# The gate biases of a recurrence: bias columns of ScalarE's activations in place of a bf16 product of TensorE

**Profiler page.** The page is one execution under the profiler, slowest core; times in us unless marked ns, Lnnn a source line. Parts: engine busy times, 40 slices in busy tenths (PEclk is TensorE's granted clock), DMA queues, the critical chain, the costliest instruction groups (busy, mean ns, idle before and its releaser), DMA issues.

```text
span 685.0 us, 19839 instructions; the slowest of 8 cores (675.4 to 685.0 us)
## 1 busy us (share of the span) xinstructions
PE 543.7 (79%) x8516; PEld 341.7 (50%) x8516; DVE 443.2 (65%) x958; ACT 321.3 (47%) x698; POOL 211.1 (31%) x317
## 2 busy tenths in 40 slices
PE   0079997746988899979888998999789879897257
PEld 0068886632455673435466533646653353674142
DVE  0757776542726784868768666876876687684544
ACT  0055553346473367763335685614569560444100
POOL 0124554300444341152324307214340711453100
PEclk9999999756985799989979999898999999799659
DMA  8200001010500100520110023200000420100021
GB/s 221 88 4 4 5 5 48 31 56 0 122 1 1 33 3 2 111 53 21 32 33 3 2 47 77 63 19 16 2 3 15 109 62 0 33 3 3 0 61 32
DMA packets 10024, 24.40 MB, mean 36 GB/s; under 512 B 2360, under 2 KB 5584, under 8 KB 8912
## 3 DMA queue, kind: packets, MB, share of 16 engines
q1 hardware_dynamic: 8400, 21.57, 12.9%
q10 hardware_dynamic: 1536, 1.55, 0.9%
HBM read 6.87 MB, written 3.67 MB: 15 GB/s over the span
## 4 chain that ended last, share of the span: by engine, by line
PE 58%; DVE 21%; ACT 10%; issue 5%; POOL 2%; ACTq 2%; DMA 1%; POOLq 0%; DVEq 0%
PE ps L427 12%; PE ps L514 7%; PE ps L694 6%; DVE sb_work L1316 5%; PE ps L706 4%; PE ps L617 4%; PE ps L536 4%; PE ps L509 3%; PE ps L601 3%; PE ps L715 2%; PE ps L681 2%; PE ps L459 2%; DVE sb_work L1106 2%; DVE sb_work L1194 2%; DVE sb_work L1100 1%
## 5 line engine op out<-in xcount | busy, mean ns | idle before, releaser
L984 ACT ACTIVATE sb_work<-ps 128x512 f32<-128x512 f32 x128 | 67.2, 600 | 73.7 <-PE ps L706 63.4
L427 PE MATMUL ps<-sb_work 64*64 64x36 f32 (+31 forms) x3024 | 89.8, 256 | 11.0 <-issue 10.3
L1316 DVE TENSOR_TENSOR sb_work<-sb_work,ps 128x512 f32<-128x512 f32 x128 | 80.1, 682 | 19.6 <-PE ps L694 18.4
L427 PEld LDWEIGHTS ps<-sb_work 64*64 64x64 f32 x3024 | 78.6, 146 | 16.6 <-issue 11.3
L1443 POOL TENSOR_TENSOR sb_work<-sb_work 128x256 f32<-128x256 f32 x64 | 45.8, 726 | 111.0 <-DVE sb_work L1334 110.9
L1392 POOL TENSOR_TENSOR sb_work<-sb_work,sb_hdelta 128x512 bf16<-128x512 f32 x32 | 37.3, 1201 | 111.6 <-DVE sb_work L1161 111.6
L694 PE MATMUL ps<-sb_work 32*128 32x128 f32 x256 | 52.6, 332 | 17.3 <-DVE sb_work L1316 15.5
L1427 POOL TENSOR_TENSOR sb_work<-sb_work 128x256 f32<-128x256 f32 x64 | 45.5, 733 | 46.4 <-DVE sb_work L1194 46.4
L514 PE MATMUL ps<-sb_work,sb_wc 128*128 128x512 f32 x128 | 57.3, 597 | 0.0
L694 PEld LDWEIGHTS ps<-sb_work 32*128 32x128 f32 x256 | 38.9, 215 | 31.2 <-DVE sb_work L1316 19.1
L1264 DVE TENSOR_TENSOR sb_work<-sb_work,ps 128x512 f32<-128x512 f32 x64 | 41.1, 684 | 19.4 <-PE ps L601 19.4
(11 more groups left out here) (173 smaller groups left out, 1078.1 us busy)
## 6 DMA issues: line engine op xcount, KB each, us to landing
sb_work<-sb_work SPq DMA_DIRECT2D x48, 256.0 KB, 4.7
out<-sb_work SPq DMA_DIRECT2D x8, 256.0 KB, 3.2
sb_work<-t_scratch SPq DMA_DIRECT2D x3, 512.0 KB, 3.6
sb_work<-in_x SPq DMA_DIRECT2D x4, 256.0 KB, 7.5
sb_work<-in_x ACTq DMA_DIRECT2D x4, 256.0 KB, 6.6
t_scratch<-sb_work SPq DMA_DIRECT2D x1, 768.0 KB, 5.8
sb_reset<-in_reset SPq DMA_DIRECT2D x1, 512.0 KB, 7.4
sb_work<-in_share_of SPq DMA_DIRECT2D x1, 512.0 KB, 6.9
```

Of the source, the lines that this page charges most:

```text
L427: ins = mm(to, w, rhs[rows], start=start, stop=stop, skip_group_check=True, tile_position=(C * h, C * (h ^ GATE_AT[g][3])))
L984: do(LMS[k % 2][:, q, :, :], ps[:, q, :].rearrange("p (h t) -> p h t", h=HEADS), ACT.Exp, bias=0.0).then_inc(exp_done.sem, 1)
L1316: tt(LM[:, q, :, :], LM[:, q, :, :], ps[:, 4, Q * q:Q * q + Q].unsqueeze(1).to_broadcast([P, HEADS, Q]), ALU.mult).then_inc(m_done.sem, 1)
```

**Starting point.**

| | before |
|---|---|
| time, median of 3 | 689.55 us (688.67 to 690.82) |
| the profiled execution | 686.8 us, its span 685.0 us on the slowest core (cores 675.4 to 685.0 us) |
| busy share of the span: PE, PEld, DVE, ACT, POOL | 79%, 50%, 65%, 47%, 31% |
| mean granted TensorE clock, cores | 0.886 to 0.898 |
| DMA from 0 to 20 us | busy share 0.88, 235 GB/s |
| L427 bf16 matmuls (the biases) | 504, 30.7 us busy |
| L427 f32 matmuls | 3024, 89.8 us busy |

**Reference program.**

```python
sk = skew(image)                                  # image is the group norm of x
feat = einsum('oc,bchn->bohn', itos_w, sk) + itos_b[None, :, None, None]
def step(carry, f_col):
    h_prev, c_prev = carry
    shifted = pad(h_prev[:, :, :-1], ((0, 0), (0, 0), (1, 0)))
    gates = (einsum('oc,bcs->bos', stos_w[:, :, 0], shifted)
             + einsum('oc,bcs->bos', stos_w[:, :, 1], h_prev) + stos_b[None, :, None] + f_col)
    i, g, f, o = split(gates, 4, axis=1)
    c_new = sigmoid(f) * c_prev + sigmoid(i) * tanh(g)
    h_new = c_prev * sigmoid(o)                   # h uses the old c
    return (h_new, c_new), h_new
x = x + unskew(scan(step, (h0, c0), feat))
```

**Modification.** The bf16 products leave the loop, and the input product now opens each sum in PSUM. The two bias vectors are loaded as columns, one channel to a partition, by eight DMAs of single f32 elements in place of six DMAs of rows; they no longer wait for a memset. VectorE adds them in one instruction in place of eight. The four activations of a step take a column of `BIAS` as their bias.

```diff
         GG, SF = ([carve(COLS) for _ in range(2)] for _ in range(2))
         FC = carve(COLS)
 
-        BVS = carve(2 * NGATE * C + PARTS)
-        BV, BSEL = BVS[:, 0:2 * NGATE * C].rearrange("p (v m) -> p v m", v=2), BVS[:, 2 * NGATE * C:2 * NGATE * C + PARTS]
-        BP = [carve(NGATE * C // 2).bitcast(BF16) for _ in range(2)]
-        WB = carve(NGATE * C // 2).bitcast(BF16)
+        BV = carve(2 * NGATE).rearrange("p (v g) -> p v g", v=2)
+        BIAS = carve(NGATE)
         BST = carve(12)
         MV = carve(2 * G4).rearrange("p (b s) -> p b s", s=2)
         DEV, VPD, RSTD, SHIFT = (carve(G4) for _ in range(4))
...
         wld, s0d = d["wl"], d["state0"]
         taps = ((0, wld[0:C, :, 0, :]), (1, wld[0:C, :, 1, :]), (2, wld[C:P, :, 1, :]))
         halves = (slice(0, C), slice(C, P))
-        bias3 = lambda r: bass.AP(wld.tensor, wld[C + r, 0, 0, 0:1].offset, [[0, PARTS], [2 * P, 2], [1, P]])
+        bias_of = lambda r, pair: bass.AP(wld.tensor, wld[C + r, pair, 0, 0:1].offset, [[1, C], [C, 2], [1, 1]])
         rec_loads = [(WT[h, s, :].rearrange("p (g m) -> p g m", g=2), w) for h in halves for s, w in taps]
         rec_loads += [(state0[h], s0d[0:C]) for h in halves] + [(pairavg, d["pairavg"])]
-        bias_loads = [(BV[h.start:h.start + PARTS, r, :].rearrange("p (g m) -> p g m", g=2), bias3(r)) for h in halves for r in range(2)]
-        bias_loads += [(BSEL[h.start:h.start + PARTS, :], d["cols"][0:PARTS, C_S:C_S + PARTS]) for h in halves]
+        bias_loads = [(BV[h, r, 2 * pair:2 * pair + 2].unsqueeze(2), bias_of(r, pair)) for h in halves for r in range(2) for pair in range(2)]
         REC_ALL, BIAS_ALL = 16 * len(rec_loads), 16 * len(bias_loads)
         loads = [(ident, "ident"), (wz, "wz"), (wdt, "wdt"), (wxbc, "wxbc"), (cw, "cw"), (wout, "wout"), (router, "router"),
                  (expert, "expert"), (cols, "cols"), (ones_di, "ones_di"), (brow, "brow"), (maskraw, "maskraw"),
...
             mm(ps[:, 5, 0:G4], pairavg, VPD, start=True, stop=True).then_inc(gn_mm, 1)
 
             pe.wait_ge(init_done, INITS)
-            pe.wait_ge(gb_step, 8)
             pe.wait_ge(xn_ready, G4)
 
             def tiles(n, s, g, rhs, N, start, stop):
...
                 for h in range(2):
                     rows, m = slice(C * h, C * h + C), slice(GATE_COL[g], GATE_COL[g] + C)
                     to = gate(g, n, h, N)
-                    w = WB[rows, m] if s is None else WT[rows, s, m]
-                    ins = mm(to, w, rhs[rows], start=start, stop=stop, skip_group_check=True,
+                    ins = mm(to, WT[rows, s, m], rhs[rows], start=start, stop=stop, skip_group_check=True,
                              tile_position=(C * h, C * (h ^ GATE_AT[g][3])))
                 return ins
 
...
 
                         pe.wait_ge(*((ig_done, 2 * (n - 1)) if two == GATE_ORDER[0] else (c_ready, n - 1)))
                     for g in two:
-                        tiles(n, None, g, ones_bf[:, 0:N], N, True, False)
-                    for g in two:
-                        tiles(n, 0, g, XN[:, a:a + (WD - 1) * (inside - 1) + 1:WD - 1, :], G4 * inside, False, False)
+
+                        tiles(n, 0, g, XN[:, a:a + (WD - 1) * (inside - 1) + 1:WD - 1, :], G4 * inside, True, False)
                 if n:
                     pe.wait_ge(h_ready, n)
                 for two in GATE_ORDER:
...
                 act.dma_start(X[C:P, b, :], xv[1, b]).then_inc(x_loaded[b], 16)
             for dst, src in rec_loads:
                 act.dma_start(dst, src).then_inc(rec_loaded, 16)
-            act.wait_ge(cleared, 1)
             for dst, src in bias_loads:
-                act.dma_start(dst, src).then_inc(bias_loaded, 16)
+                act.dma_start(dst, src, allow_slow_non_contiguous=True).then_inc(bias_loaded, 16)
             act.preload_act_table_set(LNSET)
             act.wait_ge(gn_step, 4)
             do(RSTD, RSTD, ACT.Ln, bias=0.0).then_inc(gn_std, 1)
...
             do(RSTD, RSTD, ACT.Exp, scale=-0.5, bias=0.0).then_inc(gn_std, 1)
             act.preload_act_table_set(GATESET)
             act.wait_ge(gn_ready, 1)
+            act.wait_ge(gb_step, 1)
+            bias = {g: BIAS[:, GATE_COL[g] // C:GATE_COL[g] // C + 1] for g in GATE_COL}
             for b in range(XN_ACT):
                 do(XN[:, :, b], X[:, b, :], ACT.Identity, scale=RSTD[:, b:b + 1], bias=SHIFT[:, b:b + 1]).then_inc(xn_ready, 1)
             for n in range(DIAGS):
...
                 act.wait_ge(gate_mm, 4 * n + 1)
                 if n >= 2:
                     act.wait_ge(c_ready, n - 1)
-                do(ps[:, 4 * par, 0:N], ps[:, 4 * par, 0:N], ACT.Sigmoid, bias=0.0).then_inc(gate_done, 1)
+                do(ps[:, 4 * par, 0:N], ps[:, 4 * par, 0:N], ACT.Sigmoid, bias=bias[GATE_O]).then_inc(gate_done, 1)
                 act.wait_ge(gate_mm, 4 * n + 2)
-                do(ps[:, 4 * par + 2, 0:N], ps[:, 4 * par + 2, 0:N], ACT.Sigmoid, bias=0.0).then_inc(gate_done, 1)
+                do(ps[:, 4 * par + 2, 0:N], ps[:, 4 * par + 2, 0:N], ACT.Sigmoid, bias=bias[GATE_I]).then_inc(gate_done, 1)
                 act.wait_ge(gate_mm, 4 * n + 3)
-                do(SF[par][:, 0:N], ps[:, 4 * par + 1, 0:N], ACT.Sigmoid, bias=0.0).then_inc(gate_done, 1)
+                do(SF[par][:, 0:N], ps[:, 4 * par + 1, 0:N], ACT.Sigmoid, bias=bias[GATE_F]).then_inc(gate_done, 1)
                 act.wait_ge(gate_mm, 4 * n + 4)
-                do(GG[par][:, 0:N], ps[:, 4 * par + 3, 0:N], ACT.Tanh, bias=0.0).then_inc(gate_done, 1)
+                do(GG[par][:, 0:N], ps[:, 4 * par + 3, 0:N], ACT.Tanh, bias=bias[GATE_G]).then_inc(gate_done, 1)
             act.wait_ge(h_ready, DIAGS)
             act.wait_ge(setup_step, SETUP)
             def norm_square(t, n):
...
             tt, ts, stt = nc.vector.tensor_tensor, nc.vector.tensor_scalar, nc.vector.scalar_tensor_tensor
             cp = nc.vector.tensor_copy
 
-            def gate_bias(n, ins):
-                ins.then_inc(gb_step, 1)
-                dve.wait_ge(gb_step, n)
-
             dve.wait_ge(bias_loaded, BIAS_ALL)
-            v = BV[:, 0, :]
-            gate_bias(1, tt(v, v, BV[:, 1, :], ALU.add))
-            for m in range(2):
-                gate_bias(2 + 2 * m, cp(BP[m], v))
-                gate_bias(3 + 2 * m, tt(v, v, BP[m], ALU.subtract))
-            gate_bias(6, ts(WB, BP[0], BSEL[:, 0:1], None, ALU.mult))
-            gate_bias(7, stt(WB, BP[1], BSEL[:, 1:2], WB, ALU.mult, ALU.add))
-            gate_bias(8, stt(WB, v, BSEL[:, 2:3], WB, ALU.mult, ALU.add))
+            tt(BIAS, BV[:, 0, :], BV[:, 1, :], ALU.add).then_inc(gb_step, 1)
 
             for b in range(G4):
                 dve.wait_ge(x_loaded[b], 32)
...
             tt = nc.gpsimd.tensor_tensor
             cp = nc.gpsimd.tensor_copy
 
-            nc.gpsimd.memset(BVS, 0.0).then_inc(cleared, 1)
             nc.gpsimd.memset(ones_bf[:], 1.0).then_inc(init_done, 1)
             for H in Hs:
                 nc.gpsimd.memset(H[:, 0:G4], 0.0).then_inc(init_done, 1)
```

More of the change, by code:

```diff
@@ L235, in build @@
         spilled, pads_done = sem("spilled"), sem("pads_done")
-        cleared, gb_step, fc_done = sem("cleared"), sem("gb_step"), sem("fc_done")
+        gb_step, fc_done = sem("gb_step"), sem("fc_done")
         SPILL = ((0, 16), (16, 24), (24, 28), (28, 32))
```

**After the run.** The edit saved 0.54% of the run time.

| | before | after |
|---|---|---|
| time, median of 13 runs | 690.82 us | 687.07 us |
| ratio | | 0.9946, 95% interval 0.9929 to 0.9963 |
| the profiled execution | 686.8 us, span 685.0 us | 685.99 us, span 684.2 us |
| first h (mean of 8 cores) | 40.4 us | 40.8 us |
| steps 0 to 32 (128 columns) | 51.2 us | 52.8 us |

The kernel is 0.54% faster, about 3.7 us, where 7.5 us were forecast. The lower four lines are taken from the starts of VectorE's 63 products that give h, as means over all eight cores of the two profiled executions; a step is the time from one h to the next. The recurrence ends 4.5 us sooner, about the size of the measured gain. Behind it the two executions differ by some 6 us over work that did not change (539 and 545 us from the last h to the end), so their spans alone say little.

The account below looks back on a forecast made before the run. VectorE's path was taken to bound the prelude and TensorE the recurrence, with the wait for h close behind. Gains of 4 + 2 + 2 = 8 us, less 0.5 us for waits that take over, gave 682 us, range 677 to 687 us.

Parts of the forecast that it names:

- ScalarE's activations keep shape and length: On ScalarE: the activations were taken to stay as they were, so no cost was counted for them.
- The term of the full steps: Recurrence: without bias matmuls, TensorE gains about 0.1 us a step for some 40 steps, 4 us.
- the wait for h takes over: Recurrence: h is ready only some 0.1 us before TensorE gets to it, which limits the gain per step.
- The term of the tail: Tail, 120 to 140 us: instruction count weighs; eight fewer of 56 give 0.1 us a step, 2 us over 20 steps.
- The term of the prelude: Prelude: biases land near 22 us, not 19.2, but 5.16 us of splitting become one short addition; gain 2 us.
- the saved splitting on VectorE: Prelude: 5.16 us of splitting the biases, on the path before the statistics, become one short addition.

**Why the prediction was wrong.**

The time fell by 0.54%, 690.82 to 687.07 us, where 682 us and a gain of 7.5 us were forecast. The direction was right, the size was twice what came, and each of the three terms was off.

- **"ScalarE's activations keep shape and length"** is the step that failed, and its cost is the main cause of the missing gain. The prediction put the price of the bias column on ScalarE at nothing. The shape stayed, the length did not: with a bias column from SBUF the sigmoids of 128 columns took 0.33 to 0.37 us in place of 0.26 to 0.28, the tanh 0.38 in place of 0.27. Four of them follow each other on the loop that runs through h, the products with h, the gates, c and the next h once in two steps, and add 0.26 us to it. The changed kernel with a constant in place of the column, which leaves the biases out of the result, made the 32 steps of 128 columns in 48.6 us against 52.8 us, and the kernel fell to 683.3 us (0.9897 of before).
- **The term of the full steps, 0.1 us over 40 steps, 4 us less:** TensorE was to gain the time of its bias products until the wait for h takes over. Measured over the 32 steps of 128 columns, 1.6 us more (51.2 to 52.8 us). That the loop through h stood only 0.1 us behind TensorE was read rightly; but a bound so close is passed as soon as its own parts grow. Without the longer activations the term would have been 2.5 us for those 32 steps (51.2 to 48.7 us).
- **The term of the tail, 0.1 us over 20 steps, 2 us less:** the count of instructions was named, but not what it costs, and the term was too small: the steps from 32 to 62 took 6.4 us less. TensorE was waiting for its own instructions: in the tail of the kernel before it stopped at every 256th instruction until about 1.4 us after a packet of 16,384 bytes of the instruction queue had ended, and such stops made 13.6 us in the whole recurrence. One block took 3.7 us on the mean, so a step of 56 weight loads and their matmuls comes to 1.62 us however few its columns, and one of 48 to 1.39 us. Measured from step 36 on: 1.62 and 1.38 us; the second agreement is in part chance, as in the changed kernel only the last 16 steps followed so closely behind their packets. Eight products of only 4 columns, put into each step of the changed kernel, brought it back to 1.60 us and the kernel to 1.0014 of before. This gain carries the result.
- **The term of the prelude, 2 us less:** measured 0.3 us more. The landing of the biases was put near 22 us and came at 24.8 us on the slowest core (23.1 to 25.4 us on the eight). There the eight issues of single elements took 7.1 us and ended 4.3 us later than the six had, where 2 us were counted; the saved splitting on VectorE, 5.16 us, was just paid back by 5.6 us of later landing. That the wait was on the path was right, and it was larger than the whole of the change: in the changed kernel, moving VectorE's wait for the biases behind the normalization gave 11.2 us (675.9 us).
- **What the column costs beside the bias products:** a column of zeros as bias in the kernel before, with its bias products kept, cost 1.8 us in the first 32 steps and nothing later (48.5 and 48.6 us). Where TensorE waits for its instructions, in the tail, the longer activations are hidden.

Together: +0.3, +1.6 and -6.4 us make the recurrence end 4.5 us sooner, and the kernel measured 3.7 us less. The remaining difference lies within what single executions of one kernel show behind the recurrence.

Shown by runs are the price of the bias column, the price of the instruction count in the tail and the price of the wait. That the supply of instructions also set the 128-column steps of the kernel before is not shown by a run and rests on the trace alone: TensorE went on 1.3 to 1.6 us after each packet there too, and 32 steps in 51.2 us are one block in 3.66 us. Left open is how much of those steps the array's own work would have taken beside it.

**What to carry to other kernels.**

A constant bias and a bias column are two different activations: look for both forms in the profile, here 598 and 685 ns in a stage that the change did not touch, before moving work into the column. In a stage of many short matmuls count the instructions of TensorE and compare the time of 256 of them with the spacing of the instruction queue's packets; where they agree, fewer instructions help and fewer columns do not. A wait that a change makes shorter is worth a look at where it stands: here moving it gave three times what the change gave, and whether it would have given as much in the kernel before was not run.

**What the runs showed of the hardware.**

- An activation of 128 partitions took 75 to 103 ns longer with its bias in SBUF than with a constant, at 128 columns as at 512 (87 ns), also where the column holds only zeros.
- TensorE's instructions came in packets of 16,384 bytes, one at a time. Where TensorE waited for them, the next packet mostly started 1.0 to 1.6 us after TensorE had gone on at a block's edge, took 0.9 to 1.4 us, and TensorE went on 1.3 to 1.6 us after its end. Blocks of 256 instructions then came 3.3 to 4.3 us apart, and TensorE stopped at the edges by up to 1.8 us.
- A bf16 product of 64x128 with 128 columns held TensorE up by about 0.08 us, a narrow one of 64x64 by 0.02 us; merging eight narrow ones into four wide ones cost 1.8% of the kernel, and 0.26 us a step in steps 10 to 32, where the granted clock was 1.00 in both.
- DMAs of 128 single f32 elements took 0.7 to 0.9 us each to issue on ScalarE's queue (5.5 to 7.3 us for eight, by core), against 0.4 to 0.6 us for those of the rows before (2.2 to 3.4 us for six).
